# A causal convolution over channel pairs, recast on symmetric products with host-laid Toeplitz blocks, ahead of a mixture of experts

### What is the reference?

```python
def xattn(k, v, q, ssm_kernel, D, head_dim):        # k = v = ctx_2048, q = layernorm(x)
    kv = einsum('bhil,bhjl->bijhl', k_, v_)          # all pairs (i, j) of a head's 8 channels
    y = irfft(rfft(kv, n=2 * L) * rfft(ssm_kernel, n=2 * L))[..., :L]   # causal convolution
    out = y + kv * D[None, None, None, :, None]
    out = einsum('bijhl,bhil->bjhl', out, q_)
    ...
x = x + tanh(g_xattn) * xattn(ctx, ctx, layernorm(x), ssm_kernel, D, 8)
x = x + tanh(g_ffn) * moe(layernorm(x), ...)
# moe: rms norm, router logits, softmax, top 4 of 32 experts, rows put in the experts' slots,
#      gate/up/silu/down per expert, weighted sum of the 4, plus a gated shared expert, plus its input
```

### What was edited?

- The host lays out x (channel first), the context (position on the partitions, already transposed, by group of four batches, chunk of four heads and channel), and all Toeplitz blocks (16 heads of 128 x 256). The padded scratch tensor, the reversal and the context's transposes are gone.
- Only 48 of the 64 products of a head are formed: low x low, low x high, high x high halves of the channels (16 each), in 8 chunks of four heads, three instructions of 512 elements each, in a ring of six chunks. Chunk 0 is VectorE's, 1 to 7 are GpSimd's.
- Two groups of four batches, 16 units each: one unit is one head, with one matmul of 384 columns and one of 192. VectorE multiplies a unit by q in two instructions of 256 elements and sums it in one of 512.
- The skip weight is added to the diagonal of each Toeplitz block on VectorE, one instruction of 128 elements for each of 16 heads, in program order ahead of the first multiply of a unit.
- The convolution's output is transposed with a plain identity, and VectorE scales it and adds x.
- Statistics, routing and scatter go by four batches: 16 scatters follow each of the two routings. VectorE's shared-expert work comes after the second routing.

```diff
-            sp.dma_start(filt_pad[:, P:], ker).then_inc(in_filt, 16)
-            sp.dma_start(ctx_sb[:, 0:GB], grp(ctx, 0)).then_inc(in_ctx[0], 16)
-            sp.dma_start(x_sb[:, 0:GB], grp(x, 0)).then_inc(in_x[0], 16)
-            sp.wait_ge(filt_ready, 1)
-            sp.dma_start(filt_dram, filt_pad[:]).then_inc(filt_out, 16)
-            sp.dma_start(ctx_sb[:, GB:2 * GB], grp(ctx, 1)).then_inc(in_ctx[1], 16)
-            sp.dma_start(x_sb[:, GB:2 * GB], grp(x, 1)).then_inc(in_x[1], 16)
-            bc = lambda ap, n: bass.AP(tensor=ap.tensor, offset=ap.offset, ap=[[0, P], [1, n]])
-            sp.dma_start(gates[:, 0:1], bc(g_xattn, 1)).then_inc(in_gates, 16)
-            sp.dma_start(gates[:, 1:2], bc(g_ffn, 1)).then_inc(in_gates, 16)
-            sp.wait_ge(filt_out, 16)
-
-            for n in range(NHEAD // QH):
-                sp.dma_start(toep[:, n * QH:(n + 1) * QH], bass.AP(
-                    tensor=filt_dram.tensor, offset=1 + n * QH * (P + L), ap=[[1, P], [P + L, QH], [1, L]])).then_inc(in_toep[n], 16)
-                if n < G - 2:
-                    sp.dma_start(ctx_sb[:, GB * (n + 2):GB * (n + 3)], grp(ctx, n + 2)).then_inc(in_ctx[n + 2], 16)
-                    sp.dma_start(x_sb[:, GB * (n + 2):GB * (n + 3)], grp(x, n + 2)).then_inc(in_x[n + 2], 16)
+            sp.dma_start(x_sb[:, 0:GB], x[:, 0:GB]).then_inc(in_x[0], 16)
+            sp.dma_start(ctxT[:, 0, 0], ctx[0, :, 0]).then_inc(in_ctx[0], 16)
+            sp.dma_start(toep[:, 0:QH], ker[:, 0:QH]).then_inc(in_toep[0], 16)
+            sp.dma_start(ctxT[:, 0, 1:], ctx[0, :, 1:]).then_inc(in_ctx[1], 16)
+            for n in range(1, HC):
+                sp.dma_start(toep[:, n * QH:(n + 1) * QH], ker[:, n * QH:(n + 1) * QH]).then_inc(in_toep[n], 16)
+            sp.dma_start(x_sb[:, QB:B], x[:, QB:B]).then_inc(in_x[2], 16)
+            sp.dma_start(ctxT[:, 1], ctx[1]).then_inc(in_ctx[2], 16)
...
-        def products(eng, g, hh, done):
-
-            for m in range(NB):
-                half = cT[:, g % 2, m, hh * GC // 2:(hh + 1) * GC // 2].rearrange("p (n i) -> p n i", i=HD)
-                n = GC // 2 // HD
+        def products(eng, g, hc, done):
+
+            c = ctxT[:, g, hc]
+            low, high = c[:, 0:LO], c[:, LO:HD]
+            for n, (rows, cols) in enumerate(((low, low), (low, high), (high, high))):
                 eng.tensor_tensor(
-                    kv[:, g % 2, m, hh * NHEAD // 2:(hh + 1) * NHEAD // 2].rearrange("p h (b j i) -> p (h b) j i", b=GB, j=HD),
-                    half.unsqueeze(3).broadcast_to((P, n, HD, HD)),
-                    half.unsqueeze(2).broadcast_to((P, n, HD, HD)), ALU.mult).then_inc(done, 1)
+                    kv[:, (g * HC + hc) % KR, n * LO * LO:(n + 1) * LO * LO].rearrange("p (i j) n -> p i j n", i=LO),
+                    rows.unsqueeze(2).broadcast_to((P, LO, LO, QH * NC)),
+                    cols.unsqueeze(1).broadcast_to((P, LO, LO, QH * NC)), ALU.mult).then_inc(done, 1)
...
+            def chunk(g, hc):
+                pool.wait_ge(in_ctx[2 if g else 1], 16)
+                if g * HC + hc >= KR:
+                    pool.wait_ge(unit_done, (g * HC + hc - KR + 1) * QH)
+                products(nc.gpsimd, g, hc, kv_ready)
...
-            group_products(0, (1,))
-            group_products(1, (0, 1))
-            group_products(2, (0, 1))
+            for hc in range(1, HC):
+                chunk(0, hc)
+            for hc in range(HC):
+                chunk(1, hc)
...
+            def transposed_out(g):
+
+                for lb in range(NB):
+                    act.wait_ge(t_in, NB * g + lb + 1)
+                    A(qT[:, g, :, lb * QB:(lb + 1) * QB], PREP[NB * g + lb][:].rearrange("p (b n) -> p n b", b=QB),
                       ACT.Copy).then_inc(t_out, 1)
...
+            def add_skip(hc):
+
+                dve.wait_ge(in_toep[hc], 16)
+                for h in range(QH * hc, QH * (hc + 1)):
+                    V.scalar_tensor_tensor(out=toep[:, h, 0:P], in0=ident[:], scalar=skip_sb[:, h:h + 1], in1=toep[:, h, 0:P],
+                                           op0=ALU.mult, op1=ALU.add).then_inc(skip_added, 1)
+
+            def unit_mul(g, h):
+
+                v = UNITS * g + h
                 dve.wait_ge(unit_done, v + 1)
-                if n == 0:
-                    dve.wait_ge(t_out, 4 * (g + 1))
+                if h == 0:
+                    dve.wait_ge(t_out, NB * (g + 1))
                 if v >= 3:
                     dve.wait_ge(oT_ready, v - 2)
-                ncols = QH * GB
-                q = qT[:, g, lb, hq * ncols * HD:(hq + 1) * ncols * HD].rearrange("p (n i) -> p n i", i=HD)
-                V.tensor_tensor(prod[:, v % 3].rearrange("p (n j i) -> p n j i", j=HD, i=HD),
-                                unit_bank(v)[:].rearrange("p (n j i) -> p n j i", j=HD, i=HD),
-                                q.unsqueeze(2).broadcast_to((P, ncols, HD, HD)), ALU.mult).then_inc(unit_read, 1)
-
-            def unit_sum(g, n):
-
-                hq, lb = n // NB, n % NB
-                v = UNITS * g + n
+                q = qT[:, g, h * HD:(h + 1) * HD]
+                low = unit_bank(v)[:, 0:2 * LO * LO * NC].rearrange("p (s j n) -> p s j n", s=2, j=LO)
+                V.tensor_tensor(prod[:, v % 3, 0:LO].rearrange("p j (s i) n -> p s j (i n)", s=2), low,
+                                q.rearrange("p (s i) n -> p s (i n)", s=2).unsqueeze(2).broadcast_to((P, 2, LO, LO * NC)), ALU.mult)
+                high = unit_bank(v)[:, LO * LO * NC:NE * NC].rearrange("p (i j n) -> p i j n", i=HD, j=LO)
+                V.tensor_tensor(prod[:, v % 3, LO:HD].rearrange("p j i n -> p i j n"), high,
+                                q.unsqueeze(2).broadcast_to((P, HD, LO, NC)), ALU.mult).then_inc(unit_read, 1)
+
+            def unit_sum(v):
+
+                g, h = divmod(v, UNITS)
                 dve.wait_ge(unit_read, v + 1)
-                V.tensor_reduce(oT[:, g % 2, lb].rearrange("p (b n) -> p b n", b=GB)[:, :, hq * QH * HD:(hq + 1) * QH * HD],
-                                prod[:, v % 3].rearrange("p (b n i) -> p b n i", b=GB, i=HD), AX.X, ALU.add).then_inc(oT_ready, 1)
+                V.tensor_reduce(oT[:, g, :, h * HD:(h + 1) * HD].rearrange("p n j -> p j n"),
+                                prod[:, v % 3].rearrange("p j i n -> p j n i"), AX.X, ALU.add).then_inc(oT_ready, 1)
+
+            def add_out(p):
+
+                dve.wait_ge(oT_out, p + 1)
+                row = x_sb[:, GB * p:GB * (p + 1)].rearrange("p b l -> p (b l)")
+                V.scalar_tensor_tensor(out=row, in0=B_OUT[p % 2][:], scalar=tanh_g[:, 0:1], in1=row, op0=ALU.mult,
+                                       op1=ALU.add).then_inc(x1_ready, 1)
...
             q_stats(0)
-            q_ask(0, 0)
-            q_scales(1, 0, 0)
-            dve.wait_ge(t_out, 2)
+            q_stats(1)
+            q_ask(0)
+            dve.wait_ge(in_ctx[0], 16)
             products(V, 0, 0, kv0_ready)
-            q_stats(1)
+            q_scales(0)
+            dve.wait_ge(in_skip, 16)
+            dve.wait_ge(consts, 4)
+            for hc in range(HC):
+                add_skip(hc)
             q_stats(2)
-            for g in range(G):
-                for n in range(UNITS):
-                    unit_mul(g, n)
-                    if g or n:
-                        unit_sum(g, n - 1) if n else unit_sum(g - 1, UNITS - 1)
-                    if g == 0 and n == 0:
-                        q_stats(3)
-                        q_ask(1, G - 1)
-                    if g == 0 and n == 1:
-                        q_scales(2, 1, G - 1)
-                    if g == 0 and n == 6:
+            for v in range(Q * UNITS):
+                g, n = divmod(v, UNITS)
+                unit_mul(g, n)
+                if v:
+                    unit_sum(v - 1)
+                if g == 0:
+                    if n == 0:
+                        q_ask(1)
+                    if n == 1:
+                        q_scales(1)
+                    if n == 6:
                         dve.wait_ge(tanh_ready, 1)
-                        V.tensor_scalar(gate_ident[:], ident[:], tanh_g[:, 0:1], None, ALU.mult).then_inc(gate_ready, 1)
-                    if g == 2 and n == 1:
+                else:
+                    if n == 2:
+                        add_out(0)
+                    if n == 3:
+                        out_stats(0)
+                        add_out(1)
+                    if n == 4:
+                        out_stats(1)
+                        out_ask(0)
+                    if n == 5:
+                        norms(0)
+                    if n == 10:
                         choose(0)
-                    if g == G - 1 and n == 1:
-                        place(g - 2)
-                    if g and n == (2 if g > 1 else 3):
-                        out_stats(g - 1)
-                    if g and n == (3 if g > 1 else 4):
-                        norms(g - 1)
-                    if g == 2 and n == 4:
```

(222 more changed lines are left out.)

253 lines of the change are left out of this document (103 added, 150 removed).

### Where does the old version spend its time?

One profiled execution on the slowest core, in us unless ns is written; L12 is line 12 of the kernel. 1 busy time (PEld: TensorE's weight loads), 2 busy tenths in 40 slices (PEclk: granted clock), 3 DMA queues, 4 the chain that ended last, 5 costly groups with the idle time before them and its releaser, 6 DMA issues.

```text
span 258.1 us, 4815 instructions
## 1 busy us (share of the span) xinstructions
PE 216.9 (84%) x1436; PEld 200.7 (78%) x1436; DVE 166.1 (64%) x442; ACT 122.8 (48%) x306; POOL 157.3 (61%) x123
## 2 busy tenths in 40 slices
PE   1399998699987779978988878997998999987882
PEld 1299997699786769957977767886887899887872
DVE  2989789999799746528644545454454257576654
ACT  4547621202217265556866667676776334331220
POOL 2890799922777476825756655655665057777760
PEclk9999999689999788967999999999999999999995
DMA  5999940049962122131499989999891123444441
GB/s 169 290 367 306 375 149 0 0 144 249 259 228 103 61 101 70 67 122 43 152 282 268 287 273 296 293 304 284 278 298 57 45 89 96 142 120 122 126 120 43
DMA packets 34636, 45.67 MB, mean 177 GB/s; under 512 B 3523, under 2 KB 29182, under 8 KB 34619
## 3 DMA queue, kind: packets, MB, share of 16 engines
q1 hardware_dynamic: 31515, 37.37, 47.3%
q0 software_dynamic: 3072, 8.08, 10.1%
q10 hardware_dynamic: 32, 0.00, 0.0%
HBM read 32.10 MB, written 13.66 MB: 177 GB/s over the span
## 4 chain that ended last, share of the span: by engine, by line
PE 36%; DMA 18%; DVE 15%; POOL 12%; issue 10%; SPq 5%; ACT 3%; POOLq 1%; DVEq 0%; ACTq 0%
DMA toep<-slots_scratch 15%; POOL kv L339 12%; PE bank L945 11%; PE bank L1119 5%; PE bank L1143 5%; PE bank L1005 3%; DVE prod L619 3%; DVE oT L628 3%; PE bank L1023 2%; PE bank L1106 2%; DVE kv L272 2%; PE bank L964 2%; PE bank L984 1%; PE bank L926 1%; DMA kv<-yexp_scratch,row_get 1%
## 5 line engine op out<-in xcount | busy, mean ns | idle before, releaser
L327 POOL TENSOR_TENSOR wgu_lo<-wgu,wgu_hi 128x704 fp32r<-128x704 f32 x32 | 54.1, 1692 | 36.9 <-ACT wgu_hi L462 36.9
L945 PE MATMUL bank<-kv,toep 128*128 128x128 f32 x384 | 49.5, 291 | 4.3 <-DVE prod L619 3.4
L945 PEld LDWEIGHTS bank<-kv,toep 128*128 128x128 f32 x384 | 47.9, 206 | 5.0 <-POOL kv L272 2.8
L305 POOL DMA_INDIRECT slots_scratch<-z,row_put x32 | 31.6, 986 | 23.3 <-issue 18.6
L339 POOL DMA_INDIRECT kv<-yexp_scratch,row_get x32 | 32.4, 1013 | 19.0 <-DMA yexp_scratch<-toep 9.5
L757 DVE SCALAR_TENSOR_TENSOR xeT_lo<-bank,wnc,xeT_hi 128x128 fp32r<-128x128 f32 x64 | 19.4, 347 | 27.7 <-ACT xeT_hi L508 27.7
L272 POOL TENSOR_TENSOR kv<-cT 128x1024 f32<-128x1024 f32 x14 | 27.1, 1966 | 13.3 <-PE bank L945 7.8
L1143 PE MATMUL bank<-wdn,toep 88*128 88x256 f32 x128 | 33.0, 380 | 0.3 <-DVE toep L837 0.3
L1023 PE MATMUL bank<-sdn_hi,aS_hi 88*128 88x256 f32 x64 | 21.3, 332 | 8.2 <-DVE aS_lo L743 8.2
L449 ACT ACTIVATE act_g<-bank 128x176 f32<-128x176 f32 x32 | 9.9, 317 | 36.1 <-PE bank L1005 36.1
L462 ACT ACTIVATE wgu_hi<-wgu 128x704 fp32r<-128x704 f32 x32 | 25.1, 784 | 3.7 <-DMA wdn<-in_L_ffn_w_down 3.6
(11 more groups left out here) (120 smaller groups left out, 467.6 us busy)
## 6 DMA issues: line engine op xcount, KB each, us to landing
wgu<-in_L_ffn_w_gate SPq DMA_DIRECT2D x16, 352.0 KB
wgu<-in_L_ffn_w_up SPq DMA_DIRECT2D x16, 352.0 KB
wdn<-in_L_ffn_w_down SPq DMA_DIRECT2D x16, 352.0 KB
slots_scratch<-zeros SPq DMA_DIRECT2D x1, 4096.0 KB, 22.2
toep<-slots_scratch SPq DMA_DIRECT2D x16, 256.0 KB, 5.9
yexp_scratch<-toep SPq DMA_DIRECT2D x16, 256.0 KB, 5.9
toep<-filt_scratch SPq DMA_DIRECT2D x4, 512.0 KB, 7.1
ctx_sb<-in_ctx SPq DMA_DIRECT2D x4, 256.0 KB, 4.0
```

Of the source, the lines that this page charges most:

```text
L305: nc.gpsimd.indirect_dma_start(slots_dram, bass.IndirectOffsetOnAxis(ap=row_put[:, c:c + 1], axis=0), z[:, b, :], None, bounds_check=E * C ...
L327: nc.gpsimd.tensor_tensor(gu_parts[1][:, u % 2].rearrange("p n c f -> p (n c f)"), wgu[:, u].rearrange("p n c f -> p (n c f)"), gu_parts[0 ...
L945: last = T.matmul(o, toep[:, head, (lb - m) * P:(lb - m + 1) * P], kv[:, g % 2, m, head].rearrange("p (b n) -> p b n", b=GB), start=(m == ...
```

### How long did it take before?

| what | before |
| --- | --- |
| median time | 263.73 us |
| profiled execution's span | 258.1 us |
| busy: TensorE, VectorE, ScalarE, GpSimd | 216.9, 166.1, 122.8, 157.3 us |
| first multiply of a unit by q starts (timeline) | 14.73 us |
| last sum of a unit ends (chain of waits) | 84.79 us |
| last row numbers for the scatter (row_put) start | 97.0 us |
| last scatter issue starts | 107.0 us |
| TensorE takes up the first expert rows (chain of waits) | 112.00 us |

### What happened to the run time?

The edit cost 9.5% of the run time.

The kernel takes 286.75 us (median of 4 runs, 285.75 to 289.71) in place of 263.51 (median of four runs beside it; the 263.73 above was of three): ratio 1.0945, 95% interval 1.0853 to 1.1038. The kernel is slower, as forecast, but 1.75 us above the stated range and 12.75 us above the likeliest case. The profiled execution spans 285.2 us in place of 258.1.

The account below looks back on a forecast made before the run. The prediction priced the chain up to the last scatter, paced by VectorE in the convolution: last scatter near 117 to 124 us in place of 107. Sum +10 to +16 us, less 1 or 2 us: 274 us, range 262 to 285.

Parts of the forecast that it names:

- TensorE's gain is off the path: Convolution matmuls: 18,432 columns in place of 49,152 save TensorE some 30 us, but VectorE then sets the pace.
- The skip additions wait for GpSimd: Before the first unit: VectorE's 16 skip additions take turns with GpSimd's 18 product ops, costing 8 to 15 us.
- 1.3 us for a unit (42 us for the 32): Convolution units on VectorE: two multiplies of 0.42 us each and one sum, about 1.3 us a unit, 42 us in all.
- the 14 forecast: Convolution stage besides the units: routing and statistics inside group 1 add about 13 us, stalls 1 us.
- 17 us from the end of the convolution to the last row numbers: After the convolution: routing of four batches takes about 17 us, against 12 for two.
- 16 scatters in place of 8 set the end: After the last row numbers: 16 scatters, 1.27 us apart, take 20.4 in place of 10.2 us.
- 1 or 2 us less as the expert weights are staged: Experts: all their weights are staged by the time the last rows are scattered, saving 1 or 2 us.
- The strongest way to the other side: Skip additions slip between GpSimd's ops, units run at 1.2 us; convolution ends near 67 us, kernel about 258 us.

### Why the direction was right and the size too small

The main cause of the slowdown: VectorE and GpSimd set the pace from the start to the first expert, and there the change added three costs that outweigh what it saved. Two were shown by edits of one thing each, from 286.75 us: with GpSimd's products held back until the skip additions are through the kernel takes 276.27 us; with a contiguous read in the units' sums 275.41 us; with both 266.51 us, 20.2 less. The slowdown was 23.2 us beside its own kernel before, and with both edits 5.5 us are left (against 260.98 us on that chip), so the two carry 18 to 20 us of it. The third is read from the trace of the run with both: the convolution ends 13.3 us earlier than in the kernel before (71.5 against 84.8 us), but from there the last scatter starts 40.7 us later, not 22.2. Of these 18.5 us, 7.9 are the routing of four batches in place of two, and 10.6 are 16 scatters in place of 8.

**TensorE's gain is off the path: right; its size, 30 us, wrong.** TensorE stood 18.0 us waiting for VectorE's multiply by q, so its own time did not set the end. But the forecast's 49,152 columns before are counted by the trace's records, two for each matmul, and its 18,432 after by the program's calls. On one count it is 49,152 to 36,864, some 12 us by the forecast's 1 ns a column, and of that nothing showed: the convolution's matmuls were busy 49.5 us before and 50.5 us after, at a lower granted clock (0.95 and 0.79 in the stage; with both edits, at 0.89, they were busy 44.6 us). What TensorE did lose in the stage, 63.1 to 48.0 us busy, came nearly all from its other work there (15.7 to 3.3 us). VectorE was busy for 64.6 of the stage's 70.1 us before and for 64.5 of 64.9 after: the stage got shorter by only 5.2 us. The term is not in the forecast's sum, so its size cost nothing.

**The skip additions wait for GpSimd: right, mechanism and size.** The forecast was 8 to 15 us. Beside GpSimd's products an addition took 1293 ns at the median and the 16 took 16.9 us; with the products held back each took 346 ns, the first multiply came at 16.24 in place of 27.33 us, and 10.5 us came off the time. The forecast's GpSimd op was somewhat short: 0.95 us against 1.19 to 1.23 us from one to the next (25.06 us for 21, 22.08 for 18). The Trainium skill, SBUF — State Buffer, "SBUF: two separate sides", says of VectorE ops with two SBUF inputs beside a GpSimd op that reads SBUF: an exclusive lock on the shared ports, held for the whole instruction. On VectorE's side the trace agrees: an addition is 0.95 us longer, most of one GpSimd op, and the multiplies by q, with one input in PSUM, keep their 0.41 us beside the same products.

**1.3 us for a unit (42 us for the 32): wrong, and this is the step that took the forecast out of its range.** It took the sum over from the kernel before at 0.59 us from start to start, since it reads 512 elements and writes 64 as before. The new layout makes its eight addends stand eight elements (32 bytes) apart, and the sum takes 1073 ns in place of 675. A unit is 1.65 us (0.33 + 0.33 + 0.99), 53 us for the 32; the sums cost 12.7 us more, and the convolution ended at 92.2 us and not at 79 to 86. The other work in the stage took 12 us, close to the 14 forecast. With the read contiguous the sum took 675 ns again, and the kernel 275.41 us, 1.4 us from the forecast's 274 (so near by some luck: smaller misses of both signs remain). With contiguous writes and the strided read nothing changed (1075 ns, 286.88 us), so it is the read. The Trainium skill, SBUF — State Buffer, "Door 1: The DMA port swizzle", has 16-byte lines in SBUF, each of which consecutive accesses should hit at least twice, and puts the stride that costs nothing at up to 4 elements of 4 bytes. A stride of eight hits a line once before it moves on; the runs agree that it costs, 0.40 us for 512 elements. They tried no stride between one and eight.

**17 us from the end of the convolution to the last row numbers: a little short.** It took 19.5 us (12.2 before). TensorE was busy for only 8.5 us of them and at a granted clock of 0.59; its 16 matmuls for the logits took 3.6 us at a granted clock of 0.50, behind idle stretches of 5.0 and 0.9 us, where the 8 of before took 1.1. That the low clock set the length is not shown. With the shared expert's first steps moved in between, the same 16 took 1.9 us but began 1.8 us later, and the row numbers came at the same 111.7 us.

**16 scatters in place of 8 set the end: half right.** They took 20.5 us (132.2 - 111.7), where 20.4 were forecast, and the experts waited for the last one. But the forecast treated them as the only chain. The shared expert's steps behind its first two matmul groups had been put after the second routing on all three engines, so TensorE's ten units of it ended at 133.7 us, just before the 137.2 at which the slots were loaded. With 8 scatters behind the last routing the last one began 9.9 us earlier, and the kernel took 282.47 us: 4.3 us gained, not 10. Only with the shared expert started inside the routing as well did it come down to 274.51 and 275.74 us in the best two of four runs (median 277.63).

**1 or 2 us less as the expert weights are staged: not seen.** From the first expert rows to the end the kernel before took 146.1 us, the kernel after 148.0 and the six edited ones 145.0 to 146.5.

**The strongest way to the other side** (additions slip in between, units at 1.2 us, 258 us) did not happen in either half. Even with both costs edited away the kernel took 266.51 us, 1.0284 times the kernel before: the wider routing and its scatters cost more (18.5 us) than the convolution had gained by then (13.3 us).

### What carries over to other kernels?

When a change lightens the engine that looks busiest, price the engine that then sets the pace, instruction by instruction, and with the access pattern that the new layout gives it: element counts alone hid 12.7 us here. Count the work before and after in the same unit: records of a trace are not calls of the program, and 30 us of expected gain were 12 here on one count, none of which showed in the busy time. Small VectorE ops on two SBUF operands don't belong beside a run of GpSimd ops on SBUF; moving one wait gave 10.5 us. Where two chains end within a few microseconds of each other (here 16 scatters and the shared expert), shortening one buys only the gap between them.

### What did the runs show of the hardware that was not expected?

- A VectorE sum over eight addends 32 bytes apart in SBUF took 1073 ns for 512 float elements; over neighbouring ones 675 ns. The stride of its 64 writes (512 bytes, or 4) made no difference: 1073 and 1075 ns.
- Each float32 matmul of the convolution stands in the trace as two records, of the full number of columns each: 192 calls and 384 records before the change, 64 and 128 after it.
- The turns of VectorE and GpSimd are lopsided when VectorE's ops are short. The 16 additions lost 12.1 us (16.9 against 4.8: 1.14 + 3.68), while GpSimd's products went on every 1.23 us beside them and every 1.19 us without. Before the change, when VectorE's op took 1.21 us, one GpSimd op grew from 1.89 to 2.94 us.
